# Alternating the rows of the q and k stacks in an attention and gated-MLP kernel, and moving the row maxima by two DMAs a quad

### What does this kernel compute?

```python
# x (8, 256, 512), mask (8, 512): attention with 16 heads of 16 channels, along the 512 positions
Q, K, V = (proj(W) for W in (Wq, Wk, Wv))                    # (b, head, t, 16)
att = jnp.einsum('bhqd,bhkd->bhqk', Q, K) / sqrt(16) + b[0]
att = att * m + (1.0 - m) * -1e30
att = softmax(att, axis=-1)
y = jnp.einsum('bhqk,bhkd->bhqd', att, V)                    # back to (8, 256, 512)
# then a gated MLP, 512 -> 4096 -> 512, on the 2048 rows of y; weights in 4-bit codes with a scale per 32
gate, up = xt @ Wg.T, xt @ Wu.T
inter = gelu_tanh(gate) * up
out = x + inter @ Wd.T
```

### What was edited?

In both stacks the first 32 rows of a head's half alternate: before, rows 0 to 15 held one copy of the 16 channels and rows 16 to 31 the other; after, rows 2d and 2d+1 hold the two copies of channel d. Both stacks are reordered alike, so that the product is the same. The access patterns of two of the five DMAs of a half thus begin with a dimension of 16 in place of 2. The maxima move by one DMA for each of the two parts (high, low), to both halves, in place of one for each part and half; the semaphore's count follows.

```diff
-MAX_DMAS = 4
+MAX_DMAS = 2
...
             eng.dma_start(q_stack[r:r + 32, side, slots, :],
-                          qk_dram[u, 0:1, :, heads].broadcast_to([2, DH, 4, T])).then_inc(stack_in[u], 16)
+                          qk_dram[u, 0, :, heads].unsqueeze(1).broadcast_to([DH, 2, 4, T])).then_inc(stack_in[u], 16)
             eng.dma_start(q_stack[r + 32:r + 48, side, slots, :], qk_dram[u, 1, :, heads]).then_inc(stack_in[u], 16)
-            eng.dma_start(k_stack[r:r + 32, side, slots, :], qk_dram[u, 2:4, :, heads]).then_inc(stack_in[u], 16)
+            eng.dma_start(k_stack[r:r + 32, side, slots, :],
+                          qk_dram[u, 2:4, :, heads].rearrange("n d s q -> d n s q")).then_inc(stack_in[u], 16)
...
             sp.wait_ge(max_lo_s, 4 * b + g + 1)
-            for e in range(2):
-                for i in range(2):
-                    r = HALF * e + MAX_ROW + i
-                    sp.dma_start(q_stack[r:r + 1, side, 2 * g:2 * g + 2, :].rearrange(
-                        "o h (t q) -> o (h t) q", q=P), max_rows[i][8 * e:8 * e + 8, :]).then_inc(max_in, 16)
+            for i in range(2):
+                sp.dma_start(q_stack[MAX_ROW + i::HALF, side, 2 * g:2 * g + 2, :].rearrange(
+                    "e h (t q) -> e (h t) q", q=P), max_rows[i][:, :]).then_inc(max_in, 16)
```

### What does the profiler show before the change?

One profiled execution on the slowest core, in us unless ns is written; L12 is line 12 of the kernel. 1 busy time (PEld: TensorE's weight loads), 2 busy tenths in 40 slices (PEclk: granted clock), 3 DMA queues, 4 the chain that ended last, 5 costly groups with the idle time before them and its releaser, 6 DMA issues.

```text
span 1451.7 us, 19892 instructions
## 1 busy us (share of the span) xinstructions
PE 1389.4 (96%) x7632; PEld 557.6 (38%) x7632; DVE 841.1 (58%) x993; ACT 750.2 (52%) x856; POOL 467.6 (32%) x374
## 2 busy tenths in 40 slices
PE   3688899999999999999999999999999999999999
PEld 1122233334333344444444444343434444444444
DVE  5777766776766767666766666666665421111111
ACT  1365566776666765555666655555666621111111
POOL 3012133443433444333433343333343421111110
PEclk7799889999999999999999999999999999999999
DMA  3421414533344335232133223331122224232220
GB/s 98 109 86 46 137 54 151 173 136 107 108 164 150 114 110 190 89 130 87 36 105 125 88 88 122 112 130 39 81 88 87 88 88 145 106 146 96 88 88 29
DMA packets 51151, 153.00 MB, mean 105 GB/s; under 512 B 7776, under 2 KB 21216, under 8 KB 51056
## 3 DMA queue, kind: packets, MB, share of 16 engines
q1 hardware_dynamic: 48463, 150.52, 30.0%
q10 hardware_dynamic: 2593, 1.20, 0.4%
HBM read 113.66 MB, written 37.77 MB: 104 GB/s over the span
## 4 chain that ended last, share of the span: by engine, by line
PE 84%; DVE 5%; ACT 3%; issue 3%; DMA 2%; ACTq 2%; POOL 2%; DVEq 0%; POOLq 0%
PE psum L1026 14%; PE psum L1027 13%; PE psum L1028 13%; PE psum L1074 8%; PE psum L1075 8%; PE psum L1076 8%; PE psum L962 4%; PE psum L928 4%; PE psum L978 3%; PE psum L996 3%; PE psum L906 3%; ACTq L435 1%; PE psum L916 1%; POOL dq_w L442 1%; DMA wide<-max_lo 1%
## 5 line engine op out<-in xcount | busy, mean ns | idle before, releaser
L1026 PE MATMUL psum<-y_hi,w_ring 128*128 128x512 f16 x1024 | 390.3, 381 | 0.0
L1027 PE MATMUL psum<-y_lo,w_ring 128*128 128x512 f16 x1024 | 388.9, 380 | 0.0
L1028 PE MATMUL psum<-y_hi,w_ring 128*128 128x512 f16 x1024 | 388.7, 380 | 0.0
L779 DVE TENSOR_REDUCE maxima<-psum 128x2 f32<-128x1024 f32 x192 | 233.5, 1221 | 83.9 <-PE psum L928 82.1
L576 POOL CAST big<-big 128x1024 f16<-128x1024 f32 x128 | 145.0, 1133 | 387.0 <-ACT big L708 386.8
L589 POOL TENSOR_TENSOR in_lo<-inter,in_hi 128x512 f16<-128x512 f32 x128 | 152.7, 1193 | 357.6 <-ACT in_hi L687 357.5
L819 DVE SCALAR_TENSOR_TENSOR inter<-psum,gelu 128x512 f32<-128x512 f32 x128 | 88.3, 689 | 223.2 <-PE psum L1028 205.9
L708 ACT ACTIVATE big<-psum 128x1024 f32<-128x1024 f32 x128 | 131.1, 1024 | 163.2 <-PE psum L962 162.5
L829 DVE SCALAR_TENSOR_TENSOR acc<-psum,acc 128x512 f32<-128x512 f32 x128 | 88.3, 691 | 202.9 <-PE psum L1076 202.0
L1074 PE MATMUL psum<-w_ring,in_hi 128*128 128x512 f16 x512 | 194.5, 380 | 3.9 <-ACT gelu L680 3.9
L1076 PE MATMUL psum<-w_ring,in_lo 128*128 128x512 f16 x512 | 194.0, 379 | 0.0
(11 more groups left out here) (80 smaller groups left out, 1265.9 us busy)
## 6 DMA issues: line engine op xcount, KB each, us to landing
w_ring<-w_parts SPq DMA_DIRECT2D x96, 768.0 KB, 7.2
w_parts<-w_ring SPq DMA_DIRECT2D x32, 768.0 KB, 4.4
dq_scales<-scales SPq DMA_DIRECT2D x32, 384.0 KB
qk_parts<-wide SPq DMA_DIRECT2D x62, 128.0 KB
wide<-qk_parts SPq DMA_DIRECT2D x62, 128.0 KB
small<-x SPq DMA_DIRECT2D x8, 512.0 KB, 4.5
acc<-x SPq DMA_DIRECT2D x4, 1024.0 KB, 6.8
out<-acc SPq DMA_DIRECT2D x16, 256.0 KB, 5.8
```

Source lines behind the costliest of these rows:

```text
L779: nc.vector.reduce_max(maxima[:, g % 2, n // 2:n // 2 + 9:8], psum[:, bank:bank + 2, :], AX.X).then_inc(max_red, 2)
L1026: nc.tensor.matmul(dst, w[:, 0, k % 2, cols], hi, start=(k == 0), stop=False)
L1027: nc.tensor.matmul(dst, w[:, 0, k % 2, cols], lo, start=False, stop=False)
L1028: return nc.tensor.matmul(dst, w[:, 1, k % 2, cols], hi, start=False, stop=(k == TT - 1))
```

### What were the times without the change?

| What | Value |
|---|---|
| Time, median of 3 runs | 1451.54 us (1450.16 to 1451.62) |
| Time of the profiled execution, and its span | 1453.51 us, 1451.7 us |
| PE busy | 1389.4 us, 96% of the span |
| DVE, ACT, POOL busy | 841.1, 750.2, 467.6 us |
| Chain that ended last, by engine | PE 84%, DVE 5%, ACT 3%, issue 3%, DMA 2%, ACTq 2%, POOL 2% |
| DMA queue q1, share of 16 engines | 30.0% |

### What was expected?

PE, busy all the time from 520 to 1200 us, was taken as the bound, with gains only where it waits for a stack or maxima. 5 + 3 + 0.5 = 8.5 us off gave 1443 us, range 1437 to 1448 us.

### Did it help?

New time over old: 0.9857, so faster.

The changed kernel takes 1430.71 us (median of 4 runs, 1430.49 to 1434.42) beside 1451.01 us for the kernel before on the same chip: ratio 0.9857, 95% interval 0.9843 to 0.9871, so 20.3 us faster. The profiled executions have spans of 1451.7 and 1428.7 us, 23.0 us apart, because the profiled one of before (1453.51 us) was 2.5 us over its median; parts read from the two traces add up to 23.0 us.

The account below looks back on a forecast made before the run.

Parts of the forecast that it names:

- The start, 5 us: First fill before PE starts: spreading its bytes over 16 engines brings it to about the store's time, 5 us off.
- The maxima in batches 0 and 1, 3.5 us: PE's waits for maxima lose some 3 of 5.4 us; fewer ScalarE issues may free another 0.5 us.
- In the later batches ScalarE has room and this brings nothing: After batches 0 and 1: two fewer DMA issues per quad on ScalarE gain nothing.
- The way to be slower: Batches 0 and 1: 16-engine fills delay maxima moves at eight quads by about 1 us each; about 1456 us; slower 0.06.

### Why was the prediction wrong?

It forecast 1443 us, 8.5 us faster, from three terms: 5 us at the start, 3 us of waits for the maxima, 0.5 us of ScalarE's issues. The direction and the place were right; the time of 1430.71 us is below its range. Two steps failed: the waits in batches 0 and 1 were priced by their length, with no term for TensorE's clock, and the later batches were put at nothing without a look at what ScalarE's issues hold up there.

- **The start, 5 us: right in mechanism, a little small.** It held that the first fill was long because most bytes ran on two engines, and would come down to the time of a store of the same data. The tail behind the last issue went from 9.60 to 3.49 us, the first max tile from 31.78 to 25.92 us. With the first fill alone in the new order the kernel was 0.9956 of the time before, about 6 us. "Most bytes" was too much: by the steps of the fill's semaphore (last section) only one of the two loads in question was on few engines, which is 32 of the 99 rows that are loaded for a half.
- **The maxima in batches 0 and 1, 3.5 us: too small by 8.6 us, and the largest error.** The step was to price a wait by its length, 3 us of 5.4 us in three places, and 0.5 us of issues, with no term for TensorE's clock. The stretch from the first score tile to 200 us, which is the attention of batches 0 and 1, became 12.1 us shorter (150.13 to 138.06 us). Of that, 4.5 us is idle time. The other 7.5 us is the same matmuls done in 119.6 in place of 127.1 us of TensorE's busy time, at a mean granted clock of 0.94 in place of 0.88. In the kernel before the clock fell to its lower level six times in the stretch, in the changed kernel once. Two of the six came while PE waited for maxima: at 83.1 us, and at 165.0 us, where PE waited 2.9 us until 166.5 us and what followed ran at the lower clock. The other four came in or behind pauses of 0.7 to 1.7 us in which PE waited for another engine. The profile before showed a granted clock of 0.93 in the middle of this stretch, and the prediction had no term for it. The Trainium skill, "TensorE: Matmul & The Clock Gate", section "HAM oscillation — how this bites in real kernels", describes a pattern in which waits for DMA let the clock fall and the next work starts cold; the trace agrees for two of the six falls, and shows four without such a wait.
- **What each part brought there.** By the timed runs, the new fills with four moves were 12.2 us faster than before, of which 5.9 us are the start: some 6 us in this stretch. Two moves behind the old fills were 5.8 us faster, of which 5.0 us lie behind the stretch: under 1 us in it. Both, with four moves put back from batch 2 on, were 16.6 us faster: some 11 us in it. So the fills bring more than half, and the moves some 4 us, but only with the new fills; each of these times is uncertain by 2 to 2.5 us, so that this last point is likely and not shown. The fills' share goes with the arrival of the maxima: the four moves that stand behind a fill in batches 0 and 1 landed 6.9 to 8.3 us after their first issue before, by the trace's semaphore records, 4.4 to 5.4 us with the new fills alone, 7.6 to 8.5 us with two moves alone, and 2.9 to 3.6 us with both; PE's waits for them, 5.4 us before, are 7.9 us with two moves alone and gone with the new fills alone.
- **What the moves add is in part ScalarE's time to issue.** With the new fills and four moves PE waits for no maxima, yet one pause of 1.23 us is left: four issues end 3.0 us after the first began, ScalarE's next step waits for them, VectorE for ScalarE, and PE for VectorE; the clock falls just behind, for 10.2 us. The three kernels with four moves in batches 0 and 1 have this pause at the same matmul (1.22 to 1.24 us), and the four with two moves do not. With two idle issues put behind the two moves, which end after 2.3 us, it was 0.49 us, and the time stayed (0.9846 of before, beside 0.9857).
- **It isn't the later start either.** With the first fill put back, the stretch began 4.3 us later and was still 140.4 us long.
- **"In the later batches ScalarE has room and this brings nothing": wrong by 5.0 us.** The engine has idle time there, but one step of it was late in seven places. Four issues follow one another behind a weight conversion, and the table load for the next gelu waits for them. In the kernel before (ScalarE's timeline: start us, us, engine, line):

```profile
277.28 1.48 ACT L451 ACTIVATE w_ring<-dq_w 128x1536 f16<-128x1536 f32 x1 [0.56 <-POOL dq_w L442]
...
279.32 0.67 ACTq L435 DMA_DIRECT2D wide<-max_lo  x1
280.08 1.28 ACT L680 ACT_TABLE_LOAD   x1 [1.31 <-issue]
```

With two issues, in the changed kernel, they are over before the conversion ends:

```profile
258.87 1.48 ACT L450 ACTIVATE w_ring<-dq_w 128x1536 f16<-128x1536 f32 x1 [0.57 <-POOL dq_w L441]
...
259.44 0.52 ACTq L434 DMA_DIRECT2D wide<-max_lo  x1
260.37 1.28 ACT L679 ACT_TABLE_LOAD   x1
```

  The table load follows at once instead of 1.31 us later, and PE's seven waits for gelu are gone. The row was in the trace of before (PE's waits, 200.21 to 530.09 us) and could have been read as this change's:

```profile
PE psum L1074 <- ACT gelu L680: 3.9, 7, 0.8
```

  With four moves put back from batch 2 on, the kernel lost 4.2 us again (0.9886 of before), and the wait for gelu was back with 3.5 us.
- **The way to be slower**, fills on all engines in front of the maxima, didn't occur: no kernel with all fills in the new order shows a wait of PE for the maxima's DMA. Where the moves stand behind a fill they landed 2.4 to 3.1 us after the last issue began, in place of 5.0 to 6.3 us.

The main cause of the 20.3 us is thus that the q fill no longer holds up what stands behind it. With the fills alone in the new order the kernel is 0.9916 of the time before, 12 us faster: 5.9 us at the start, the rest in batches 0 and 1. The two moves add the remaining 8 us: some 4 us in batches 0 and 1 with the new fills, and 4.2 us (5.0 us between the two traces) behind them, because ScalarE reaches its gelu in time. The largest single part, 7.5 of the 23.0 us between the two traces, is TensorE's clock in batches 0 and 1.

One thing stays open: why the clock falls at one small pause and not at another. With the new fills and four moves PE was idle for 19.2 us in the stretch, hardly more than the 18.5 us with two moves, yet the profiled run had 35 us at the lower clock in place of 16. The pause of 1.23 us and the fall behind it account for 10 of these 19 us. Three more of its falls, at 103, 171 and 185 us, stand at pauses that the changed kernel has with the same length and passes without one. Single falls vary among the kernels with both parts, too: the pause of 1.66 us ahead of one matmul is followed by a fall with the first fill put back and with the idle issues, and by none in the changed kernel. The sum is steadier. The mean clock of the span, which every timed run has, was 0.974 to 0.982 in the kernel before and with two moves alone, 0.979 to 0.983 with all fills or the first fill alone, and 0.983 to 0.988 in the four kernels that have both parts in batches 0 and 1; a small part of the step from before is the start, which is shorter with the new first fill. No run changed one pause alone.

### What carries over to other kernels?

Before pricing a wait by its length, look at the granted clock of its stretch: where it is under 1.00, fewer pauses can also shorten the work between them, here by more (7.5 us) than the pauses themselves (4.5 us). A small transfer that lands much later than its like elsewhere (6 us here, 1.7 us in a quiet place) was here held up by the large one ahead of it; look at how that one is spread over the engines as well as at the number of issues. And an engine with idle time can still be late at one step of each round: look for a small wait that repeats and for what stands in front of it.

### What did the runs show of the hardware?

- Of the two loads of a fill that the change splits otherwise, only one was on few engines. By the trace's records of the fill's semaphore, one half's five DMAs made 55 steps before and 68 after, 13 more: one DMA went from 3 steps to 16. That is the q load, whose source began with a repeat of two; k's source, its high and low part of 16 channels that lie one behind the other, was then already spread. No run changes q's load or k's alone. The Trainium skill, "DMA: Bandwidth & Descriptors", section "Why a DMA increments its semaphore by 16 and not by 1", says that the number of engines is the largest up to 16 that divides the slowest dimension of both patterns, that each of them makes one step, and that the sequencer which issues the DMA makes the rest; two engines and one step for the rest agree with the 3.
- By the same count each move of the maxima went from eight engines (9 steps) to two (3 steps), and it landed no later: 1.6 us after its issue in quiet places, where it was 1.7 us.
- The time to issue changed with the order of the rows, but not load by load: k's load, whose source has one dimension more, went from 0.42 to 0.58 us on SyncE's queue, and so did the two loads of low q and high k, whose patterns are as before. In the kernel with the old order in the first fill alone both figures stand side by side, 0.42 and 0.44 us for these two in the first fill and 0.58 us in the next. So the pattern of the load itself isn't the cause, or not all of it. A move of the maxima went from 0.63 to 0.52 us on ScalarE's queue.
